# Cross attention rounds: order of maxima, remainders and scores on three engines

**Profiler page.** How to read it: one execution, slowest core, us unless ns; L and a number is a source line. 1 busy time by engine, 2 the same in 40 slices (tenths; PEclk the granted TensorE clock), 3 DMA queues, 4 the chain that set the end, 5 groups by cost and what they waited for, 6 DMA issues and landing times.

```text
span 806.9 us, 13531 instructions
## 1 busy us (share of the span) xinstructions
PE 677.0 (84%) x3680; PEld 514.8 (64%) x3680; DVE 591.4 (73%) x1416; ACT 500.2 (62%) x995; POOL 355.9 (44%) x338
## 2 busy tenths in 40 slices
PE   5798978888888679699897987987997988876795
PEld 3265857666666557477675765766776767665584
DVE  4868667788788637778688787787687877875576
ACT  2842347788888634676577576666765776764520
POOL 0144986455555334442452533534523525422323
PEclk9969998999999969899899999998999999998798
DMA  8720304444444620465555545554454455354611
GB/s 313 250 105 1 130 8 87 78 89 89 86 91 91 160 60 0 105 134 134 125 79 132 130 77 128 123 125 80 117 130 102 106 130 129 75 134 105 106 40 52
DMA packets 208210, 85.47 MB, mean 106 GB/s; under 512 B 188144, under 2 KB 192752, under 8 KB 208176
## 3 DMA queue, kind: packets, MB, share of 16 engines
q1 hardware_dynamic: 208176, 85.07, 45.8%
HBM read 37.86 MB, written 1.05 MB: 48 GB/s over the span
## 4 chain that ended last, share of the span: by engine, by line
PE 36%; DVE 25%; ACT 12%; issue 12%; DMA 8%; POOL 5%; DVEq 1%; ACTq 1%; SPq 0%; POOLq 0%
PE bank L1759 10%; PE bank L1760 10%; PE bank L1761 10%; DMA ptb<-phl 7%; DVE p L1576 6%; ACT p L1002 4%; DVE px L1563 4%; PE bank L1782 3%; DVE yb L1545 2%; ACT px L994 2%; DVE otl L1585 2%; DVE phl L1392 1%; DVE qtl L1552 1%; POOL wkl L527 1%; DVE small L1538 1%
## 5 line engine op out<-in xcount | busy, mean ns | idle before, releaser
L1576 DVE SCALAR_TENSOR_TENSOR p<-px,small,p 128x512 f16<-128x512 f32 x128 | 139.9, 1094 | 63.2 <-ACT p L1002 63.2
L994 ACT ACTIVATE px<-px,small 128x512 f32<-128x512 f32 x128 | 91.5, 716 | 119.2 <-DVE small L1563 119.1
L1002 ACT ACTIVATE p<-px,small 128x512 f16<-128x512 f32 x128 | 91.0, 712 | 20.1 <-DVE small L1571 19.9
L1563 DVE CUSTOM_DVE_ANT_0 px<-bank,mk 128x512 f32<-128x512 f32 x128 | 83.7, 683 | 24.2 <-PE bank L1761 24.1
L655 POOL TENSOR_TENSOR small<-small,half 128x4 f32<-128x4 f32 x32 | 32.2, 1007 | 107.3 <-DVE small L1540 107.3
L1759 PE MATMUL bank<-pta,vh 128*128 128x256 f16 x128 | 40.3, 315 | 46.0 <-DVE otl L1585 46.0
L627 POOL TENSOR_TENSOR wql<-wqraw,wqh 128x512 fp32r<-128x512 f32 x32 | 46.0, 1461 | 29.5 <-ACT wqh L856 26.4
L864 ACT ACTIVATE rowp<-rowp,nrm 128x128 f32<-128x128 f32 (+1 forms) x128 | 52.1, 450 | 9.5 <-DVE nrm L1431 9.1
L1431 DVE CUSTOM_DVE_ANT_0 rowp<-bank,bias 128x128 f32<-128x128 f32 (+1 forms) x128 | 40.5, 354 | 23.5 <-PE bank L1945 21.2
L1759 PE MATMUL bank<-wol,oth 128*128 128x512 f32 x128 | 55.3, 432 | 1.1 <-issue 1.1
L1759 PE MATMUL bank<-kl,qth 128*128 128x512 f32 x128 | 55.5, 433 | 0.4 <-DVE qtl L1552 0.4
(11 more groups left out here) (261 smaller groups left out, 2057.1 us busy)
## 6 DMA issues: line engine op xcount, KB each, us to landing
wqraw<-in_wqT SPq DMA_DIRECT2D x8, 1024.0 KB, 5.5
woraw<-in_woT SPq DMA_DIRECT2D x8, 1024.0 KB, 5.6
waraw<-in_waT SPq DMA_DIRECT2D x1, 3072.0 KB, 15.6
ctxn<-in_ctx SPq DMA_DIRECT2D x2, 1024.0 KB, 13.7
ctr<-in_ctxT SPq DMA_DIRECT2D x8, 256.0 KB, 2.9
wkraw<-in_wkT SPq DMA_DIRECT2D x1, 2048.0 KB, 8.0
wvraw<-in_wvT SPq DMA_DIRECT2D x1, 2048.0 KB, 7.8
m<-in_m0T SPq DMA_DIRECT2D x2, 512.0 KB, 3.7
```

Source lines behind the costliest of these rows:

```text
L994: act.activation(px[k][:], px[k][:], ACT.Exp, scale=-1.0, bias=xmx[:, k:k + 1], accum_out=xz[:, k:k + 1]).then_inc(s_exp, 1)
L1002: act.activation(p16[u % 2][:, q, 0, :], px[k][:], ACT.Copy, scale=xzi[:, k:k + 1]).then_inc(r_high, 1)
L1563: dve.tensor_tensor_reduce(px[k][:], bank[k][:], mk[:, q, :], -1.0, 3e38, ALU.add, ALU.min, xmx[:, k:k + 1]).then_inc(s_max, 1)
L1576: dve.scalar_tensor_tensor(p16[u % 2][:, q, 1, :], px[k][:], xzi[:, k:k + 1], p16[u % 2][:, q, 0, :], ALU.mult, ALU.subtract).then_inc(r_l ...
```

**Starting point.**

- median of three runs: 805.82 us
- profiled execution, its span: 808.73 us, 806.9 us
- busy: TensorE, VectorE, ScalarE, GpSimd: 677.0, 591.4, 500.2, 355.9 us
- chain that ended last: PE 36%, DVE 25%, ACT 12%, issue 12%, DMA 8%, POOL 5%
- 600 to 650 us: PE, DVE, ACT, POOL busy: 43.43, 38.79, 34.34, 21.41 us
- the same stretch, mean granted TensorE clock: 0.97 of full speed
- transposing DMA of probabilities, issue to landing: 3.1 us

**Task.**

```python
q = (x @ q_proj_w.T).reshape(2, 256, 32, 128).transpose(0, 2, 1, 3)
k = (ctx @ k_proj_w.T).reshape(2, 512, 8, 128).transpose(0, 2, 1, 3)
v = (ctx @ v_proj_w.T).reshape(2, 512, 8, 128).transpose(0, 2, 1, 3)
q = rmsnorm(q, q_norm_w)
k = rmsnorm(jnp.repeat(k, 4, axis=1), k_norm_w)
v = jnp.repeat(v, 4, axis=1)
scores = jnp.einsum('bhqd,bhkd->bhqk', q, k) / np.sqrt(128) + mask
attn = jax.nn.softmax(scores, axis=-1)
out = jnp.einsum('bhqk,bhkd->bhqd', attn, v)
x = layernorm(x + out.transpose(0, 2, 1, 3).reshape(2, 256, 4096) @ o_proj_w.T)
```

**Patch.** No operation is added or taken away; only the order in each engine's list changes. On VectorE the maxima of unit `u + 2` go in front of the low parts of unit `u + 1` and of the output's low part of unit `u - 1` in all groups (the last group had them there already). The sum of squares of a query tile moves from the end of one round to the front of the next, and the additions of the projections move to later places (tile 0 from round 6 to 7, tile 1 from 7 to round 0 of the next group, tile 3 from round 1 to 2). On TensorE the scores and the transposition of queries go in front of projection and query chunk. On ScalarE the exponentials go in front of the query work. On GpSimd the power for query tile 0 goes behind two of the four low parts of the output weights, and that for tile 1 behind all four.

```diff
 # GpSimd, pool_group
+                wo_low(g, (0, 1))
                 if more:
                     query_power(g * T + T, 0)
-                wo_low(g, (0, 1))
+                wo_low(g, (2, 3))
                 if more:
                     query_power(g * T + T + 1, 1)
-                wo_low(g, (2, 3))
-                if more:
                     query_power(g * T + T + 2, 0)
 # ScalarE, act_group
-                    if more and 2 <= u < 6:
-                        query_square(g * T + T + u - 2, u % 2)
-                    if more and u >= 4:
-                        query_high(g * T + T + u - 4, u - 4)
-                    if first and u == 0:
-                        wq_high_parts(1)
                     if u < 6:
                         scores_exp(g, u + 2)
                     elif more:
                         scores_exp(g + 1, u - 6)
+                    if first and u == 0:
+                        wq_high_parts(1)
...
                     if u in (2, 3):
                         wo_high_half(g, u - 2)
+                    if more and u >= 4:
+                        query_high(g * T + T + u - 4, u - 4)
+                    if more and 2 <= u < 6:
+                        query_square(g * T + T + u - 2, u % 2)
 # VectorE, dve_group
-                    if not more and u < 6:
+                    if more and 3 <= u < 7:
+                        query_sum(g * T + T + u - 3, (u - 3) % 2)
+                    if u < 6:
                         scores_max(g, u + 2)
-                    if u < 7:
-                        row_low(g, u + 1, 0)
                     elif more:
-                        row_low(g + 1, 0, 0)
+                        scores_max(g + 1, u - 6)
                     if u:
                         output_low(g, u - 1)
                     elif not first:
                         output_low(g - 1, 7)
                     if u < 7:
-                        row_low(g, u + 1, 1)
+                        rows_low(g, u + 1)
                     elif more:
-                        row_low(g + 1, 0, 1)
+                        rows_low(g + 1, 0)
+                    if first and u == 0:
+                        query_low(3, 3)
+                    if u < 3 and not first:
+                        add_projection(g * T - 3 + u, 1 + u)
+                    if u == 7:
+                        add_projection(g * T, 0)
                     if more and 3 <= u < 7:
                         query_rows(g * T + T + u - 3, (u - 3) % 2)
-                    if u == 1 and not first:
-                        add_projection(g * T - 2, 2)
-                    if more and u < 6:
-                        scores_max(g, u + 2)
-                    elif more:
-                        scores_max(g + 1, u - 6)
-                    if first and u == 0:
-                        query_low(3, 3)
                     if more and u >= 4:
                         query_low(g * T + T + u - 4, u - 4)
-                    if u == 1 and not first:
-                        add_projection(g * T - 1, 3)
-                    if u == 6:
-                        add_projection(g * T, 0)
-                    if u == 7 and more:
-                        add_projection(g * T + 1, 1)
-                    if more and 2 <= u < 6:
-                        query_sum(g * T + T + u - 2, u % 2)
 # TensorE, pe_group
+                    if u < 6:
+                        unit_scores(g, u + 2)
+                    elif more:
+                        unit_scores(g + 1, u - 6)
+                    if first and u == 0:
+                        transpose_queries(3, 1)
+                    if more and u >= 4:
+                        transpose_queries(g * T + T + u - 4, u % 2)
                     if u == 1 and not first:
                         project(g * T - 1, 3, g - 1)
                     if more and 2 <= u < 6:
                         query_chunk(g * T + T + u - 2, u - 2, range(C), g + 1)
                     if u >= 6:
                         project(g * T + u - 6, u - 6, g)
-                    if more and u >= 4:
-                        transpose_queries(g * T + T + u - 4, u % 2)
-                    if u < 6:
-                        unit_scores(g, u + 2)
-                    elif more:
-                        unit_scores(g + 1, u - 6)
-                    if first and u == 0:
-                        transpose_queries(3, 1)
                     unit_output(g, u)
```

**Effect.** New time over old: 0.9637, so faster.

The kernel took 775.83 us in the median (774.39 to 777.14), against 804.56 us for the kernel before (four runs): a ratio of 0.9637 (0.9574 to 0.970), 28.7 us less. The profiled execution's span is 775.4 us, against 806.9.

What follows compares the result with a forecast made beforehand. The gain was taken as capped by TensorE: 47.5 us of work plus 3 of waits make 50.5 a group against 55.2; seven times 4.7 saved is 33, less 5 gives 28 saved, 778 us, range 762 to 802.

Steps and rivals of the forecast that it cites:

- The hole on VectorE: After the reciprocal in each round, VectorE idles 1.19 us for ScalarE's high part; 1.4 us of maxima would fill it.
- The output remainder, put 1.4 us later: On VectorE, the output remainder was to move 1.4 us further from the round's start, so TensorE still waits in round 0.
- The low parts, taken as long operations: VectorE's remainders in a round were taken as 1.26, 0.47 and 1.36 us of work, ahead of query rows and maxima.
- VectorE's own work, 44 us a group: Group period of 55.2 us less 11.3 us of VectorE waits for high part, exponentials and scores: near 44 us.
- TensorE's own work, 47.5 us: Group period of 55.2 us less TensorE's 7.4 us wait for the output remainder: near 47.5 us.
- Waits left in round 0, 3 us allowed: TensorE still waits for the output remainder, then about 1.5 us for the previous group's projection sum: 3 us a group.
- 50.5 forecast: Group period after the change: 47.5 us of TensorE's work plus 3 us of waits, 4.7 us saved from 55.2.
- The 5 us taken off: Deducted from 33 us for transposed low parts (3.1 us of DMA after a later start) and a query chain closer to its users.
- the 33 of the sum: Saving over the seven hand-overs between cross attention's eight weight groups: seven times 4.7 us, before 5 us is deducted.
- the 28 us: Net saving forecast for the kernel: 33 us over seven hand-overs less 5 us, giving 778 us.
- The ring named as the way to the other side: VectorE's maxima wait for scores behind TensorE's output product, remainder behind them; 0.3 us in 56 rounds gives 823 us; slower: 0.08.

**Why the prediction was right, and where its terms were off.**

The prediction was 778 us (762 to 802), and 775.83 us was measured. The change puts VectorE's maxima of the unit two ahead in front of the low parts of the unit one ahead, with their scores first on TensorE. The main cause of the gain of 28.7 us lies on TensorE, over four groups of output weights in the middle. It waits less for what VectorE hands it, 4.05 us a group in place of 7.4, and its own work takes 46.6 us in place of 48.2, at a granted clock of 1.00 in place of 0.94 to 0.97. Each group then takes 50.65 us in place of 55.6. The new places of the maxima and of the scores are needed together for it. With only the maxima moved the kernel took 917.9 us, with the maxima alone moved back 854.6, with TensorE's order alone put back 871.4, all slower than the 804 to 809 us of the kernel before. TensorE's new order alone, and the new orders of ScalarE and GpSimd by themselves, were not run.

**The hole on VectorE: right as a place, wrong as the cause.** VectorE waited 34.9 us over four groups for ScalarE's high part, and after the change not at all. But with only the maxima moved the hole was gone too, and the kernel took 917.9 us. And with GpSimd's long subtractions of weights cut to slivers (which leaves out most of the weights' low parts) and the old order kept, VectorE still waited 33.4 us there, in 200 us, and the kernel took 784.6 us, most of the gain without filling the hole.

**The output remainder, put 1.4 us later: it comes sooner.** TensorE's wait of the kernel before is all for this one operation. In round 0, where that wait is longest, the remainder started 3.30 us behind VectorE's reciprocal before and 1.94 us after, because it has also moved in front of the first low part, out of the way of the hole. The stall there fell from 4.08 to 1.56 us. What this one move is worth alone was not run.

**The low parts, taken as long operations: they are short ones that meet GpSimd.** They read two tiles in SBUF and took 1100 ns on average before, 783 after; the prediction took 1.26 and 1.36 us of a low part as its own duration, and it was two times 0.7. Without GpSimd's long subtractions the new order is worth 2.5 us a group, with them 4.7, or 1.3 (0.4 to 2.3) against 3.6% by the ratios of the runs. So between a third and a half of the gain is the order itself, and the rest goes together with the order keeping VectorE's work off GpSimd's. Not all of what the low parts lose is won, as the small scaling operations took back 20.5 of their 45 us. And shorter low parts are not enough: with only the maxima moved they took 767 ns, in 917.9 us.

**VectorE's own work, 44 us a group: near for the kernel before, too high after.** It is 43.5 us of busy time before and 40.45 after. It did not set the end, so the miss cost nothing in the sum.

**TensorE's own work, 47.5 us: 0.9 too high.** It is 50.65 - 4.05 = 46.6 us. The prediction had 47.5 from one of the shorter groups, and left the clock out; the mean before was 48.2. Before, TensorE stood still for 4.08 us in round 0 and its granted clock then was down; two stretches of 5 us of the kernel before, the second with TensorE at work again:

```profile
550.00:555.00 5.00, 1.82 (x10) 1.18 (x8) 3.39 (x9) 4.57 (x9) 2.59 (x3) 0.96 0.55 103
555.00:560.00 5.00, 4.10 (x16) 3.13 (x17) 3.67 (x9) 2.24 (x5) 1.57 (x1) 0.50 0.56 105
```

0.50 is 1.2 GHz, the lower of the two levels. Over one group the mean was 0.94 to 0.97 before and 1.00 after, where no stall is longer than 1.6 us. The Trainium skill, "TensorE: Matmul & The Clock Gate", Part 1, calls the lower level the state of an idle array which activity releases; the trace agrees with its 0.50 behind the long stall. So the stalls avoided paid twice: 3.4 us a group as waits and 1.6 as busy time (48.2 to 46.6), which together are the 4.95 us that these groups became shorter.

**Waits left in round 0, 3 us allowed: 2.0 measured**, 1.56 for the output remainder and 0.43 for the previous group's projection sum, for which 1.5 was allowed.

**A wait that was not foreseen: 2.0 us a group.** ScalarE stands 3.4 us in round 2 for the load of the output weights, and TensorE behind it 1.31 and 0.69 us. The load takes 5.5 us. It starts at 502.60 us, when SyncE has issued two transposing DMAs of 1.23 and 1.24 us, which wait for VectorE's low parts; the projection that frees the buffer had its last matmul at 499.73. In the kernel before ScalarE came to this copy 7.9 us after the load was issued (510.33 to 518.19), and now after 2.0. The query copy and the sum of squares, now directly in front of the next maxima, pass the delay on. With the weights copied one round later, and GpSimd's order as before, the kernel took 749.2 us, 26.6 less again and nearly as much as the change gained. Both stalls went, but they are 2.0 us a group, some 14 us in seven; the profiled spans differ by 28.8 us, of which 8 lie ahead of round 3 of the first group. Where the rest comes from stays open. The closeness of 50.5 forecast to 50.65 measured is thus three misses that cancel: 0.9 too much own work, 1.0 too much in round 0, 2.0 for a wait left out. That is luck, and not a sum that was right.

**The 5 us taken off** for the transposed low parts and the query chain: no trace shows them. From the first group to the last the kernel gained 33.2 us, as the 33 of the sum, and the profiled spans differ by 31.5, so 1.7 were lost outside. The median of the runs moved by 28.7, because the profiled execution of the kernel before was 4.2 us above its median and that of the changed one 1.3. So the 28 us come near for another reason than the one given.

**The ring named as the way to the other side is real.** VectorE waits for scores behind the previous output product, TensorE for the remainder behind the maxima. With the scores first it costs VectorE 5.5 us a group in waits for scores (1.0 before), but TensorE's own waits fall. With the query chunk in front of the scores it costs 3.9 us of VectorE and 2.1 us of TensorE in every round, where 0.3 us a round was thought of.

Open is how much of the part put down to GpSimd is a low part's longer time and how much GpSimd's own results coming later; the cut took away both. The later copy of the weights also moved two operations on GpSimd, which were not tried apart from it.

**What to carry to other kernels.**

With in-order engines in a ring, the place of one operation on one engine is not a change by itself: of orders that gain 3.6% together, one made without the rest lost 13%, and the whole without one of its two main moves lost 5 and 8%. Moving them together, and then asking which load or copy comes too late for the new round, is the second half of the work: here it gave another 3.3%. Follow the operation that the busiest engine waits for, here the output remainder, and see whether it comes sooner. Before an idle hole is called the cause, compare the durations of the operations beside it with their shortest ones elsewhere: a long operation may be a short one waiting for a neighbour.

**What the runs showed of the hardware.**

A VectorE operation with two inputs in SBUF took longer while GpSimd subtracted. Before, GpSimd's subtractions cover both low parts (1.27 and 1.36 us):

```profile
575.82 2.97 POOL L636 TENSOR_TENSOR wol<-woraw,woh 128x512 fp32r<-128x512 f32 x2
```

After, the subtractions begin behind the low parts, and a tiny operation of VectorE's, 0.17 us otherwise, takes 1.25 us under them (GpSimd's row, then VectorE's):

```profile
514.95 2.75 POOL L636 TENSOR_TENSOR wol<-woraw,woh 128x512 fp32r<-128x512 f32 x2 [2.09 <-ACT woh L951]
```
```profile
515.23 1.25 DVE L1568 TENSOR_SCALAR small<-small 128x2 f32<-128x2 f32 x1
```

GpSimd pays as well: its subtraction of output weights took 1.49 us before and 1.34 after on average. The maxima, with one input in PSUM, stay at 0.68 to 0.69 us, also under such subtractions (GpSimd's row, then VectorE's):

```profile
539.22 2.53 POOL L627 TENSOR_TENSOR wql<-wqraw,wqh 128x512 fp32r<-128x512 f32 x2
```
```profile
539.82 0.69 DVE L1562 CUSTOM_DVE_ANT_0 px<-bank,mk 128x512 f32<-128x512 f32 x1 [0.33 <-PE bank L1750]
```

 The Trainium skill, "SBUF — State Buffer", section "Who interferes with whom", says that the two engines share a pair of SBUF ports, that a VectorE instruction with two SBUF inputs contends with a GpSimd one that reads SBUF, that `tensor_scalar` can contend too, and one with at most one SBUF input outside the two-port modes does not. The rows above agree on all three kinds.
